# Expert stage's opening loads and first norm placed in the last scan row; last stage's opening per tile

**Profiler page.** How to read it: one execution, slowest core, us unless ns; L and a number is a source line. 1 busy time by engine, 2 the same in 40 slices (tenths; PEclk the granted TensorE clock), 3 DMA queues, 4 the chain that set the end, 5 groups by cost and what they waited for, 6 DMA issues and landing times. The chain is left out here.

```text
span 1475.2 us, 18637 instructions
## 1 busy us (share of the span) xinstructions
PE 1253.2 (85%) x6433; PEld 687.4 (47%) x6434; DVE 955.1 (65%) x1272; ACT 614.9 (42%) x1019; POOL 569.9 (39%) x375
## 2 busy tenths in 40 slices
PE   7877878787676737978998669999999999999998
PEld 3444435545554423435776334444444444444443
DVE  6898899999999957695665475645542444342222
ACT  5658866866886732433443243421131103110000
POOL 0866985995998506526664211000200110000000
PEclk8895896797568968989999889999999999999999
DMA  6001103103010065458664424110400030000000
GB/s 246 5 17 56 58 15 115 58 1 115 1 57 29 0 206 190 116 151 272 186 185 149 165 94 148 58 58 29 129 1 0 14 115 0 1 1 29 1 0 29
DMA packets 45376, 114.37 MB, mean 78 GB/s; under 512 B 6356, under 2 KB 7636, under 8 KB 44024
## 3 DMA queue, kind: packets, MB, share of 16 engines
q1 hardware_dynamic: 37320, 86.41, 17.0%
q0 software_dynamic: 7984, 27.01, 6.6%
HBM read 83.12 MB, written 30.28 MB: 77 GB/s over the span
## 5 line engine op out<-in xcount | busy, mean ns | idle before, releaser
L301 POOL TENSOR_TENSOR s_drive<-s_du,s_b_all 128x1024 f32<-128x1024 f32 x128 | 304.8, 2402 | 112.7 <-DVE s_state L604 76.9
L604 DVE TENSOR_TENSOR_SCAN s_state<-scan_decay,s_drive 128x1024 f32<-128x1024 f32 x128 | 291.4, 2283 | 5.9 <-PE scan_turned L733 2.4
L733 PE MATMUL scan_turned<-s_ident,s_state 128*128 128x128 f32 x1024 | 188.2, 333 | 71.2 <-DVE s_acc L616 43.5
L733 PEld LDWEIGHTS scan_turned<-s_ident,s_state 128*128 128x128 f32 x1024 | 146.4, 172 | 150.8 <-DVE s_state L604 89.1
L475 ACT ACTIVATE scan_decay<-s_delta,s_a_neg 128x511 f32<-128x511 f32 x256 | 165.8, 682 | 97.0 <-DVE s_state L604 94.7
L2047 DVE SCALAR_TENSOR_TENSOR f_hid<-ffn_u,f_sg 128x512 f32<-128x512 f32 x64 | 44.2, 691 | 226.8 <-PE ffn_u L2178 226.8
L2178 PE MATMUL ffn_g<-f_xt,f_wg 128*128 128x512 f16 x768 | 176.3, 379 | 11.5 <-DVE f_hid L2047 8.7
L2178 PE MATMUL ffn_u<-f_xt,f_wl 128*128 128x512 f16 x768 | 176.2, 379 | 0.0
L616 DVE SCALAR_TENSOR_TENSOR s_acc<-scan_turned,s_c_col,s_acc 128x512 f32<-128x512 f32 x224 | 157.9, 742 | 28.1 <-PE scan_turned L733 23.5
L2187 PE MATMUL ffn_out<-f_wo,f_h 128*128 128x512 f16 x768 | 175.6, 379 | 0.0
L1909 ACT ACTIVATE f_sg<-ffn_g 128x512 f32<-128x512 f32 x64 | 38.2, 597 | 312.2 <-PE ffn_g L2178 312.1
(11 more groups left out here) (282 smaller groups left out, 1679.7 us busy)
## 6 DMA issues: line engine op xcount, KB each, us to landing
expert_out_scratch<-m_xs_rest SPq DMA_DIRECT2D x39, 256.0 KB, 2.1
s_b_all<-b_rows_scratch SPq DMA_DIRECT2D x4, 2048.0 KB, 7.1
s_b_all<-b_rows_scratch SPq DMA_DIRECT2D x4, 1536.0 KB, 8.0
m_raw_dn<-w_down SPq DMA_DIRECT2D x10, 512.0 KB, 7.2
s_xs<-x SPq DMA_DIRECT2D x4, 1024.0 KB, 5.6
x_scratch<-s_xs SPq DMA_DIRECT2D x4, 1024.0 KB, 4.3
m_mix<-w_out POOLq DMA_DIRECT2D x8, 512.0 KB, 7.8
xn_scratch<-m_xn SPq DMA_DIRECT2D x4, 1024.0 KB, 6.4
```

What stands on the lines that cost most here:

```text
L301: nc.gpsimd.tensor_tensor(drive[:, k % RING], du[:, b % 2, 2 * j:2 * j + 2, :], b_all[:, n, :].unsqueeze(1).broadcast_to([P, 2, L]), ALU.m ...
L604: nc.vector.tensor_tensor_scan(dst, by, add, 0.0, ALU.mult, ALU.add).then_inc(scan_done, 1)
L733: mm = nc.tensor.transpose(dst[:, e * P:(e + 1) * P], src(e), ident[:])
```

**Starting point.**

| what | value |
|---|---|
| median of 3 runs | 1474.15 us |
| the profiled execution's own time | 1477.04 us |
| its span | 1475.2 us |
| mean granted clock of TensorE | 0.896 of full speed |
| PE (TensorE) busy | 1253.2 us, 85% |
| DVE (VectorE) busy | 955.1 us, 65% |
| ACT (ScalarE) busy | 614.9 us, 42% |
| POOL (GpSimd) busy | 569.9 us, 39% |
| one decay exponential on ACT, 128x511 | 682 ns |
| chain that ended last | PE 30%, issue 8%, DVE 4%, DMA 2% |

**Reference program.**

```python
x = x + tanh(g_xattn[0]) * ssm(ctx_1024, layernorm(x))
#   ssm: state = state * exp(delta * A) + delta * u * B ;  y = sum_n state * C ; (y + D * u) * silu(z)
x = x + tanh(g_ffn[0]) * moe(layernorm(x))
#   moe: shared expert gelu(x @ sw1 + sb1) @ sw2 + sb2, and the two experts with the largest logits
x = x + tanh(g_xattn[1]) * (layernorm(x) @ softmax(q @ k.T).T)      # q, k of ctx_1024
x = x + tanh(g_ffn[1]) * (fwht(silu(x @ W1.T) * (x @ W3.T)) @ W2.T)
```

**Modification.** In the scan, buffers are shared with the expert stage (class `Shared`): the first weights go where the convolution's taps and padded context lay, x1 of row 0 where the sums of even rows lay, the constants where taps lay. The last two rows' x1 stay in the chip and are neither stored nor loaded. The first norm is made in states 8 to 14 of the last scan row, on ScalarE and GpSimd. The first weight split, the turn and the logits of the expert stage take another order. In the last stage the loads wait for the gathers, the last norm and both turns go tile by tile, and two of the mixing tiles instead of four stand ahead of the feed-forward.

```diff
 # scan_block, SyncE
                 if b:
-                    store_x1(b - 1)
+                    if b <= 2:
+                        store_x1(b - 1)
                     if b + 1 < B:
                         load_x(b + 1)
-            store_x1(B - 1)
-            sp.wait_ge(x1_out, 16 * B)
+            sp.wait_ge(conv_done, ET * (B - 1))
+            sp.dma_start(shared.raw_up[0], w["w_up"][:, 2 * NE:2 * NE + 2, :]).then_inc(shared.raw_in[0], 16)
+            sp.dma_start(shared.raw_dn[:, 0], w["w_down"][:, 2 * NE:2 * NE + 2, :]).then_inc(shared.raw_in[0], 16)
...
+            sp.wait_ge(mul_done, LT * (B - 1))
+            sp.wait_ge(x1_out, 32)
+            sp.dma_start(kept.x0[:], x1[0].rearrange("(t p) d -> p t d", p=P)).then_inc(shared.x_in[0], 16)
+            sp.wait_ge(decay_done, 2 * (unit(B - 2, NS - 1, 1) + 1))
+            sp.dma_start(shared.rest[:, 0], x1[1].rearrange("(t p) d -> p t d", p=P)).then_inc(shared.x_in[1], 16)
+            sp.wait_ge(turned_done, place["skip", B - 1, 0, LT - 1] + 1)
+            for dst, src in shared.constants(w):
+                sp.dma_start(dst, src).then_inc(shared.consts, 16)
+            sp.wait_ge(shared.first_xn, LT)
+            sp.dma_start(xn_rows[0:L].rearrange("(t p) d -> p t d", p=P), shared.xn[:, 0]).then_inc(shared.xn_sent[0], 16)
+            sp.wait_ge(x1_done, LT * B)
 # scan_block, GpSimd
+            def ahead_rstd():
+                pool.wait_ge(shared.first_stat, STATS)
+                nc.gpsimd.tensor_scalar(ahead[:, 3], ahead[:, 2], 1.0 / D, EPS, ALU.mult, ALU.add).then_inc(shared.first_rstd, 1)
+                pool.wait_ge(shared.first_rstd, 1)
+                nc.gpsimd.tensor_tensor(ahead[:, 4], ahead[:, 3], half[:], ALU.pow).then_inc(shared.first_rstd, 1)
+                pool.wait_ge(shared.first_rstd, 2)
+                nc.gpsimd.tensor_tensor(ahead[:, 5], ahead[:, 1], ahead[:, 4], ALU.mult).then_inc(shared.first_rstd, 1)
+                    if b == B - 1 and n == 13:
+                        ahead_rstd()
 # scan_block, ScalarE
+            def ahead_sum(i):
+                if i == 0:
+                    act.wait_ge(shared.x_in[0], 16)
+                    act.wait_ge(delta_done, ET * B)
+                nc.scalar.activation(shared.xn[:, 0, i, :], kept.x0[:, i, :], ACT.Copy, accum_out=ahead[:, 0, i:i + 1])\
+                    .then_inc(shared.first_stat, 1)
+            def ahead_square(i):
+                act.wait_ge(shared.first_stat, LT + 1)
+                nc.scalar.activation(shared.xn[:, 0, i, :], kept.x0[:, i, :], ACT.Square, bias=ahead[:, 1, i:i + 1],
+                                     accum_out=ahead[:, 2, i:i + 1]).then_inc(shared.first_stat, 1)
+            def ahead_norm(i):
+                act.wait_ge(shared.first_rstd, 3)
+                nc.scalar.activation(shared.xn[:, 0, i, :], kept.x0[:, i, :], ACT.Identity, bias=ahead[:, 5, i:i + 1],
+                                     scale=ahead[:, 4, i:i + 1]).then_inc(shared.first_xn, 1)
+            def ahead_of(n, half):
+                if n in (8, 9):
+                    ahead_sum(2 * (n - 8) + half)
+                if n == 10 and half == 0:
+                    ahead_mean()
+                if n in (10, 11):
+                    ahead_square(2 * (n - 10) + half)
+                if n in (13, 14):
+                    ahead_norm(2 * (n - 13) + half)
 # last row: ahead_of(n, 0) behind decay_of(b, n, 0) and scaled_of(b, n - 2), ahead_of(n, 1) at the end of state n
 # moe_block: no loads of x1, of constants and of raw(0), raw(1) on SyncE; ScalarE
+            split_up(0)
+            turn_hi(0)
+            split_down(0)
             act.wait_ge(consts, 16 * CONSTS)
...
-            turn_hi(0)
-            split(0)
             split(1)
 # moe_block, VectorE
-            stats_of(0)
-            nc.vector.tensor_scalar_add(var_eps[:, 0:LT], mv[:, 0:LT, 1], EPS).then_inc(var_done, 1)
-            norm_of(0)
+            split_up(0)
+            turn_lo(0)
+            split_down(0)
             dve.wait_ge(consts, 16 * CONSTS)
...
-            turn_lo(0)
-            split(0)
             split(1)
 # moe_block, TensorE
-            pe.wait_ge(consts, 16 * CONSTS)
             turn(0)
-            logits(0)
             shared_up(0)
             for g in range(SHARED):
                 if g + 1 < SHARED:
                     shared_up(g + 1)
+                if g == 0:
+                    logits(0)
                 shared_down(g)
 # ffn_block, SyncE, ScalarE
+            for i in range(LT):
+                sp.wait_ge(y_in[i], 32)
             raw_of(0)
...
             qk_of(0)
+            exp_of(0)
             split(0)
-            exp_of(0)
 # ffn_block, VectorE
             for i in range(LT):
                 x3_of(0, (i,))
-                ins = stats_of(0, x3_done, i + 1, i)
-            variance(ins)
-            norm_of(1, 0)
-            mix(range(LT))
+                link(stats_of(0, x3_done, i + 1, i))
+                link(nc.vector.bn_aggr(mv[:, i, :], stat[:, i, :]))
+                nc.vector.tensor_scalar_add(var_eps[:, i:i + 1], mv[:, i, 1:2], EPS).then_inc(var_done, 1)
+                if i:
+                    norm_tile(i - 1)
+            norm_tile(LT - 1)
             turn_lo(0, range(DT))
+            mix((0, 1))
 # ffn_block, TensorE
-            turn_x(XQ, 0, 0, range(DT))
+            turn_first(XQ, 0)
...
-            mix(range(LT))
-            turn_x(XT, 1, 0, range(DT))
+            mix((0, 1))
+            turn_first(XT, 1)
...
-                            pe.wait_ge(mix_lo, max(t, LT))
+                            pe.wait_ge(mix_lo, t)
```

More of the change, by code:

```diff
@@ L39, with scan_block @@
 SLOTS = 8
-def scan_block(nc, w, x, ctx_t, x1, b_rows):
+def scan_block(nc, w, x, ctx_t, x1, xn_rows, b_rows, kept, shared):
     ADDED = 2
@@ L84, in scan_block @@
         shift = sb("shift", [P, LT])
+        ahead = sb("ahead", [P, 6, LT])
         sz = sb("sz", [P, LT, DI])
@@ L89, in scan_block @@
         c_col = sb("c_col", [P, 2, LT, 64])
-        sp_y = sb("sp_y", [P, ET, L])
+        sp_y = shared.xn[:, 1]
         sp_l = sb("sp_l", [P, ET, L])
-        sp_r = sb("sp_r", [P, ET, L])
-        delta = sb("delta", [P, 2, ET, L])
-        du = sb("du", [P, 2, ET, L])
+        sp_r = shared.xn[:, 0]
+        delta = [shared.rest[:, 0], sb("delta", [P, ET, L])[:]]
+        du = [sb(f"du{i}", [P, ET, L])[:] for i in range(2)]
         drive = sb("drive", [P, RING, 2, L])
         state = sb("state", [P, 2, ET, L])
-        acc = sb("acc", [P, 2, LT, DI])
+        acc = [kept.x0[:], sb("acc", [P, LT, DI])[:]]
         decay = [stack.enter_context(nc.psum_tensor(f"scan_decay{i}", [P, 2, 512], F32)) for i in range(2)]
@@ L560, in _ @@
                             skip_of(b + 1)
+                    else:
+                        ahead_of(n, 1)
             scaled_of(B - 1, NS - 2)
@@ L845, in next_stage, with __init__, sb, sem @@
                 (self.gates[:, 0:1], w["g_xattn"][1:2].partition_broadcast(P)),
                 (self.gates[:, 1:2], w["g_ffn"][1:2].partition_broadcast(P)))
-def moe_block(nc, w, x1, x1s, xn_rows, expert_out, w_mix, kept):
+class Shared:
+    CONSTS = 12
+    def __init__(self, nc, stack, kept):
+        def sb(name, shape, dt=F32):
+            return stack.enter_context(nc.sbuf_tensor("shared_" + name, shape, dt))
+        def sem(name):
+            return stack.enter_context(nc.semaphore("shared_" + name))
+        self.rest = sb("rest", [P, B - 1, LT, D])
+        self.xn = sb("xn", [P, 2, LT, D])
+        self.raw = sb("raw", [P, TAPS * CT * DI])
+        up = 2 * DT * P
+        self.raw_up = [part.rearrange("p (t q) -> p t q", t=2) for part in (kept.early[:, 0:up], self.raw[:, 0:up])]
+        self.raw_dn = self.raw[:, up:3 * up].rearrange("p (k t d) -> p k t d", k=2, t=2)
+        sizes = (NE * TT, TT, RT, TT, P, P, DT * NE, HT, 2, D)
+        ends = [3 * up + end for end in itertools.accumulate(sizes)]
+        expert_no, self.thresholds, self.tile_no, self.token_no, self.lane_no, self.lower, self.small, self.b_up, self.gates, b_down = (
+            self.raw[:, end - size:end] for size, end in zip(sizes, ends))
+        self.expert_no = expert_no.rearrange("p (e t) -> p e t", e=NE)
+        self.b_down = b_down[0:GR]
+        self.pick = self.xn[0:GR, 1].rearrange("p t d -> p (t d)")[:, 0:GR * P]
+        self.consts = sem("consts")
+        self.x_in = [sem("x_in_first"), sem("x_in_second")]
+        self.raw_in = [sem("raw_in_even"), sem("raw_in_odd")]
+        self.xn_sent = [sem("xn_sent_even"), sem("xn_sent_odd")]
+        self.first_stat = sem("first_stat")
+        self.first_rstd = sem("first_rstd")
+        self.first_xn = sem("first_xn")
+    def constants(self, w):
+        return ((self.small, w["gate_w"]), (self.b_up, w["b_up"]), (self.pick, w["pick"]), (self.b_down, w["b_down"]),
+                (self.lower, w["lower"]), (self.expert_no, w["expert_no"]), (self.thresholds, w["thresholds"]),
```

(47 more changed lines are left out.)

156 lines of the change are left out of this document (76 added, 80 removed).

**Forecast.** Two openings, at the scan's end and the last stage, were taken as the bound, TensorE waiting for serial loads and VectorE work; 16 + 7 - 2 = 21 us gave 1453 us, range 1443 to 1463.

**Effect.** Run time went down by 1.5%.

The changed kernel takes 1452.32 us, median of four runs (1450.89 to 1453.73), against 1475.24 us for the kernel before with four runs beside it (1470.08 to 1480.39). The ratio is 0.9845, with a 95% interval of 0.9807 to 0.9882: 22.9 us less. The profiled execution has a span of 1451.9 us against 1475.2 us.

A forecast was written before the change was run, and what follows sets the result against it.

The forecast's parts named there:

- The opening of the expert stage: Scan's end to the shared expert: first products 17 us earlier without round trip, statistics and norm; 16 us of gain counted.
- The last scan row: End of the scan: ScalarE gets about 12 more passes, a late decay delays busy VectorE; 2 us lost.
- The last stage: Opening of the last stage: loads held back, norm and turn tile by tile, mixing splits moved; 7 us gained together.
- the loads held back behind the gathers: Last stage's opening: VectorE's wait for the first gathered rows falls from 9.4 us to 4 us.
- the order of norm, turn and mixing: Last stage's opening: norm and turn tile by tile, four mixing splits behind the turn; about 4 us more.
- the part given back: First feed-forward tiles of the last stage: part of the about 4 us from the new order is lost again.
- its main term: Scan's end into the shared expert: 16 us gained by removing the x1 round trip, statistics and norm.
- The rival that it named: Decay and scan loop: ScalarE's passes cost 12 us in full, opening keeps only some 4; about 1482 us; no separate chance.

**Why the prediction was right in its sum, and where a step of it missed.**

The prediction gave 1453 us, by 16 us gained at the scan's end, 7 at the last stage's opening, and 2 lost in the last scan row; 1452.3 us were measured, 22.9 less than the kernel before beside it. The main cause is the one it named: between the scan's last x1 and the first shared product stood a chain of store, load, statistics and norm, in which TensorE was idle for 20.2 us, and without it the whole stretch fell from 25.5 us to 6.9.

- **The opening of the expert stage** was forecast to shrink by 17 us up to the first shared product and by 16 up to the first down product. Counted from the last x1 it shrank by 18.6 and 17.9 us. Experiments show two links of the 18.6. With the last row's store alone put back, the stage began 4.3 us later, and the kernel took 1458.4 us against 1453.4 beside it. With the first norm alone put back into the stage, the stretch grew by 5.8 us. That kernel took 1456.7 us against 1453.4, but its profile reached the first shared product no later than the change's (535.1 and 535.7 us), since its untouched first rows ran 5 us earlier, so it is the stretch and not the time that shows the norm. The wait for x1 to come back was not put back by itself; the kernel before shows it as 5.9 us between the load's issue at 531.6 us and the statistics at 537.4. The 2.6 us that remain are ascribed to the new order of turn and weight split, which was not tried either.
- **The last scan row**, forecast to lose 2 us, lost 1.4 us against the kernel before and 2.0 us against the kernel without the early norm (3.3 by the one profile of the early norm whose first rows came as early as that kernel's). The loss is small only because the norm's data comes early. With the stores of the last two rows put back, the third row's x1 was stored at 462.3 us by SyncE's queue, x1 of row 0 was asked for behind it at 466.2 us instead of 446.0, ScalarE waited 9.1 us for it ahead of a decay, the scan ended 10.3 us later, and the kernel took 1468.6 us. With the last row's store alone the scan ended as in the change. The prediction did not see that the dropped store makes the early norm cheap: it counted the store as a link behind the scan only.
- **The last stage** was forecast to give 4 us by the loads held back behind the gathers and 4 by the order of norm, turn and mixing, with 1 of them given back. The loads are eight (four of weights, four of the mixed output weights) that SyncE issued between 830.3 and 835.1 us in the kernel before. The first wait fell as forecast, from 9.4 us to 5.3, and with the loads beside the gathers again it was 9.0. The lead (by how much the same instruction starts earlier than in the kernel before) grew by 7.1 us up to the first feed-forward product in the first profile and by 8.7 in a second one of the same kernel; the first had its attention products partly at half clock (6.67 us against 5.34). Up to there the forecast of 8 holds. The step that missed is the part given back. A seventh pair of mixing tiles behind the first product costs TensorE 2.6 us between the fourth and the fifth hidden tile; with four mixing tiles ahead again nothing was lost there, and the lead at the first product had grown by 3.1 us less (in that kernel the first product also waits for its whole input). Another 2.1 and 1.8 us were lost behind the fifth tile, most of it in one more stretch at half clock. So 4.6 and 4.4 us went back and not 1, and at the last hidden tile the stage is worth 2.5 and 4.3 us, not 7. With the old last stage nothing went back behind the first product (20.6 us of lead there, 20.8 at the end), and the kernel took 1456.7 us, ratio 0.9856 (0.9831 to 0.9881), which the intervals do not tell from the whole change's 0.9845: that the last stage gains is seen in the traces and not in the times.
- **Not forecast**: the expert stage's later part added 4.6 us of lead (16.6 to 21.2). In all nine profiles with the changed expert stage it added 2.3 to 4.7 us, so it is no accident of one trace. Some of it is visible: the shared expert's down product at the third batch took 5.30 us before and 4.16 after, since the half clock covered all of it before and part of it after, and a pair of small VectorE operations in the routing took 2.59 us before and 1.45 after. No run isolated this, and the cause of the rest is open.

The terms of the forecast were 16, -2 and 7, in sum 21 us. Those of the first trace are 17.9, -1.4 and 2.5, and 4.6 that no term had, in sum 23.6. So the forecast came this near by luck in part: 4.5 us too much in the last stage stood against 4.6 that it did not foresee, while its main term, with three quarters of the sum, was right within 2 us. The rival that it named (ScalarE's passes in full in the loop of decay and scan, 12 us) did not come: ScalarE got 7.4 us more to do and the row took 1.4 us longer, so most of the passes fell into its idle time.

That down product of the shared expert, in TensorE's timeline of the kernel before and then of the change:

```profile
640.18 5.30 PE L1536 MATMUL moe_out<-m_dn,m_h 128*128 128x512 f16 x12
```

```profile
622.61 4.16 PE L1626 MATMUL moe_out<-m_dn,m_h 128*128 128x512 f16 x12
```

**What to carry to other kernels.**

Between two stages, list what stands between the last result and the first product of the next (store, wait, load, statistics, norm) and move each link into the stage before, beginning with the data that is already on the chip. Here the store was worth 4.3 us, and the norm 5.8 less the 2.0 to 3.3 that it cost where it went, while the whole reordering of the last stage came to 2.5 and 4.3 us in two profiles. Before work is put into an engine's program ahead of something critical, look at the queue that brings its data, since one store that waits for a late result holds every load behind it: that was 10 us. And a product moved out of a waiting time into a full one costs its whole length there (1.96 us and a wait of 0.64), so read the lead at several places behind the change, to the end, and not at the first.

**What the runs showed of the hardware.**

The first scan rows, which no experiment touched, came at two different speeds. The first row's x1 began at 223.3 to 225.8 us in seven profiles and at 218.0 to 219.1 us in three, and both kinds occur with one and the same scan program. The busy times and the granted clock of the change, and then of the kernel with four mixing tiles ahead, over the stretch from 100 to 226 us:

```profile
100.00:226.00 126.00, 100.93 (x432) 61.64 (x430) 110.94 (x98) 88.71 (x130) 98.41 (x54) 0.80 0.10 38
```

```profile
100.00:226.00 126.00, 97.81 (x440) 61.04 (x439) 114.51 (x100) 90.46 (x134) 100.21 (x55) 0.83 0.13 47
```

The mean granted clock is 0.80 and 0.83, from stretches at half clock (1.2 GHz) that lie at other places between those at the full 2.4 GHz: the first begins at 17.9 us in the one and at 26.8 in the other. The Trainium skill (TensorE: Matmul & The Clock Gate, What's actually happening) states that the gate's measure of activity runs free and does not start anew with a kernel. The traces fit that, with the first row's x1 at 223.3 and 219.1 us under the same scan program; that the clock makes all of the 4.2 us, no run isolated. One profile's span can hide a change of this size: with the first norm back in the expert stage, one profile had its first x1 at 218.0 us, and its span was 1453.2 us against the change's 1451.9. So the lead has to be taken from a point behind such a difference.

The gathers that GpSimd issues were slowed by loads that SyncE issues: 5.3 us of wait without them and 9.0 us with them. The Trainium skill (DMA: Bandwidth & Descriptors, Issuing engines are not separate DMA queues) states that transfers started by ScalarE, SyncE or GpSimd run on the same 16 DMA engines and interleave; the trace agrees, with those 3.7 us.
